# Two steps moved in the order of work: two weight splits ahead of a root on GpSimd, and a hidden layer one chunk later on TensorE

### What does this kernel compute?

```python
x = x + gnn0(layernorm(x), adj)   # masked attention, 8 heads of 16, projection Wo
x = x + ffn0(layernorm(x))        # H = gelu(x @ W1 + b1); softmax gate, top 1 of 8 experts:
                                  # p[e] * (H @ Wd[e] + bd[e]), Wd[e] is 512 x 128
x = x + gnn1(layernorm(x), adj)   # cosine attention on normalised features
x = x + ffn1(layernorm(x))        # top 2 of 8 experts: w[e] * (gelu(x @ W1[e] + b1[e]) @ W2[e] + b2[e])
```

### What was edited?

On GpSimd, chunks 14 and 15 are split before the root "ln2b" and not behind it. On TensorE, `first_hidden(1)` stands behind the sixth group of tile 1's expert products and not behind the fifth.

```diff
-            for c in range(WD_CHUNKS, 14):
+            for c in range(WD_CHUNKS, 16):
                 split(c)
             power("ln2b")
             pool.wait_ge(S["ln2"], 4)
-            for c in range(14, 21):
+            for c in range(16, 21):
                 split(c)
             power("f0")
...
-            experts_tile(1, [(2, rows_back, 1), (4, first_hidden, 1)])
+            experts_tile(1, [(2, rows_back, 1), (5, first_hidden, 1)])
```

### What did one profiled run look like?

The page is one execution under the profiler, slowest core; times in us unless marked ns, Lnnn a source line. Parts: engine busy times, 40 slices in busy tenths (PEclk is TensorE's granted clock), DMA queues, the critical chain, the costliest instruction groups (busy, mean ns, idle before and its releaser), DMA issues.

```text
span 157.2 us, 2672 instructions
## 1 busy us (share of the span) xinstructions
PE 146.8 (93%) x854; PEld 109.6 (70%) x854; DVE 117.4 (75%) x335; ACT 96.3 (61%) x190; POOL 85.2 (54%) x119
## 2 busy tenths in 40 slices
PE   7898699899998999999999979879999999999991
PEld 2356486456685678887778849657888888888891
DVE  3779599666665279759989670854999899998973
ACT  3267468445878885279434368318894966966900
POOL 8879999939997999699576060310000033123030
PEclk9999999999999999999999999999999999999998
DMA  5997648997000956000000000000000000000002
GB/s 169 302 270 209 155 116 259 347 245 288 18 0 10 317 189 224 0 0 0 6 0 0 0 0 4 0 0 0 0 2 6 0 0 0 0 0 4 0 0 67
DMA packets 6925, 12.61 MB, mean 80 GB/s; under 512 B 1088, under 2 KB 1984, under 8 KB 6848
## 3 DMA queue, kind: packets, MB, share of 16 engines
q1 hardware_dynamic: 6224, 11.86, 24.5%
q0 software_dynamic: 288, 0.30, 0.8%
q10 hardware_dynamic: 400, 0.30, 0.7%
HBM read 10.22 MB, written 0.26 MB: 67 GB/s over the span
## 4 chain that ended last, share of the span: by engine, by line
PE 57%; POOL 10%; DVE 9%; DMA 9%; SPq 6%; ACT 3%; issue 3%; POOLq 1%; DVEq 0%; ACTq 0%
PE ps L1245 55%; DMA w_raw<-in_chunks 7%; SPq L326 5%; POOL w_lo L451 2%; DMA x_sb<-in_x 2%; POOL w_lo L452 2%; POOL w_hi L448 2%; POOL bd_st L506 2%; DVE xn L856 1%; ACT big L791 1%; DVE stats L837 1%; POOL root L440 1%; SPq L314 1%; DVE w_hi L1151 1%; POOLq L118 1%
## 5 line engine op out<-in xcount | busy, mean ns | idle before, releaser
L468 POOL TENSOR_TENSOR o_sb<-o_sb,part 128x512 f32<-128x512 f32 x5 | 6.9, 1382 | 40.4 <-DVE part L1192 34.3
L888 DVE CUSTOM_DVE_ANT_0 ps<-ps,mask 128x512 f32<-128x512 f32 x32 | 22.0, 704 | 6.4 <-PE ps L1245 6.2
L791 ACT ACTIVATE big<-ps,early_sb 128x512 f32<-128x512 f32 x32 | 20.8, 684 | 8.3 <-PE ps L1245 8.3
L586 ACT ACTIVATE big<-ps 128x1024 f32<-128x1024 f32 x16 | 16.4, 1027 | 6.7 <-PE ps L1245 6.4
L1245 PE MATMUL ps<-q_st,k_st 128*128 128x256 f32 x64 | 18.2, 374 | 0.0
L1245 PE MATMUL ps<-k_st,q_st 96*128 96x512 f32 x32 | 13.9, 455 | 2.0 <-DMA q_st<-h_lo 1.0
L1245 PE MATMUL ps<-maskT,identb 128*128 128x512 bf16 (+3 forms) x42 | 15.0, 357 | 0.4 <-ACT big L728 0.4
L1245 PE MATMUL ps<-w_hi,h_hi 128*128 128x512 f32 (+1 forms) x36 | 14.1, 391 | 0.0
L1151 DVE TENSOR_TENSOR h_lo<-big,h_hi 128x512 fp32r<-128x512 f32 x16 | 12.6, 810 | 1.3 <-ACT h_hi L799 1.0
L1245 PE MATMUL ps<-w_lo,h_hi 128*128 128x512 f32 (+1 forms) x36 | 13.3, 368 | 0.0
L1245 PEld LDWEIGHTS ps<-q_st,k_st 128*128 128x128 f32 x64 | 12.5, 195 | 0.9
(11 more groups left out here) (258 smaller groups left out, 402.3 us busy)
## 6 DMA issues: line engine op xcount, KB each, us to landing
w_raw<-in_chunks SPq DMA_DIRECT2D x12, 256.0 KB, 7.7
adj_sb<-in_adj SPq DMA_DIRECT2D x4, 256.0 KB, 5.4
k_raw<-in_chunks SPq DMA_DIRECT2D x4, 256.0 KB, 3.1
big<-in_chunks SPq DMA_DIRECT2D x4, 256.0 KB, 3.4
late_sb<-in_late SPq DMA_DIRECT2D x1, 988.5 KB, 9.1
sel<-late_sb SPq DMA_DIRECT2D x1, 512.0 KB, 9.7
q_raw<-in_chunks SPq DMA_DIRECT2D x2, 256.0 KB, 4.2
early_sb<-in_early SPq DMA_DIRECT2D x1, 387.0 KB, 3.4
```

The source lines that it names most:

```text
L586: nc.scalar.activation(big[:, 2 * h:2 * h + 2, :], ps[:, b:b + 2, :], ACT.Exp, scale=DH ** -0.5)\
L791: nc.scalar.activation(whole[:, c, :], ps[:, (c + 1) % 4, :], ACT.Gelu, bias=e_("fb1", i, E * KT)).then_inc(S["h_act"], 1)
L888: nc.vector.tensor_tensor_reduce(out=ps[:, n % 2, :], in0=ps[:, n % 2, :], in1=mask[:, t, :], scale=1.0, scalar=-3e38, op0=ALU.add, op1=AL ...
```

### What were the times without the change?

| what | us or share |
|---|---|
| median of 3 runs | 158.38 (157.38 to 159.07) |
| profiled execution, its own time | 159.07 |
| its span | 157.2 |
| TensorE (PE) busy | 146.8 (93%) |
| VectorE (DVE) busy | 117.4 (75%) |
| ScalarE (ACT) busy | 96.3 (61%) |
| GpSimd (POOL) busy | 85.2 (54%) |
| PE's share of the chain that ended last | 57% |
| mean granted clock of TensorE | 0.996 |

### What was predicted before the run?

The prediction took TensorE to bound the kernel from the attention's second part to the last propagation: 0.4 us at the transposes plus 0.7 at the last GELU, 158.4 + 1.1 = 159.5 us, range 158.4 to 160.3.

### What happened to the run time?

Change in run time: +0.51%.

| what | before | after |
|---|---|---|
| median (lowest to highest), 20 executions each | 157.79 (157.22 to 159.07) | 158.69 (158.19 to 161.77) |
| ratio after / before | | 1.0051, 95% interval 1.0032 to 1.0070 |
| profiled execution, its own time | 159.07 | 158.62 |
| its span | 157.2 | 156.8 |

The change made the kernel slower by 0.5%: 0.0051 x 157.79 = 0.8 us, with an interval of 0.5 to 1.1 us. The ratio leaves out disturbed executions. The profiled execution of the kernel before, 159.07 us, was its slowest of twenty, so the two spans can't be subtracted: the one of after is even 0.4 us shorter. Stretches inside the two traces have to be compared.

The account below looks back on a forecast made before the run.

Parts of the forecast that it names:

- TensorE's chain bounds the kernel there and reaches the end: From the attention's second part to the last propagation, TensorE's matmuls run almost without a gap; its 1.1 us reaches the end.
- The rival: VectorE, combining the experts, sets the later pace; GpSimd hands later roots and norms over sooner: 157.9 us, no own chance.
- two splits ahead of the root use up TensorE's margin at the transposes: Transposes of the second half's normalised tiles: root ln2b after chunks 14 and 15, TensorE stalls about 0.4 us.
- its own delay of 2.3 us: VectorE writes the two normalised tiles at about 67.6 and 67.9 us, 2.3 us later than before.
- a margin of 1.8: TensorE's slack before it comes to the normalised tiles' transposes at 67.42 us, in the kernel before: 1.8 us.
- the prediction's 66.6 us: When GpSimd is free for root ln2b, after four more half subtractions of about 0.70 us for chunks 14 and 15.
- the hidden layer one group later costs 0.7 us at the last GELU: Before tile 2's bias: three 512-column matmuls ahead of first_hidden(1) delay ScalarE's GELU chain, leaving TensorE 0.7 us short of work.
- nothing comes back behind tile 2: After tile 2, TensorE's chain feeds every wait the profile shows; the split chunks' earlier start returns nothing.
- The starting number, 158.4 us: Whole kernel: the time of the kernel before, to which the prediction added its 1.1 us.
- The sum of 1.1 us: At tile 2: 0.4 us stall at the transposes plus 0.7 us for first_hidden(1) moved back.

### What the prediction had right, and the step that failed

The main cause of the outcome: two waits of TensorE, which in the kernel before ran there almost without a gap and whose chain reaches the end. Both together add 1.34 us to the stretch between the first bias matmuls of tile 1 and tile 2 (7.64 to 8.98 us), 0.2 us come back in the next stretch, and the 75.5 us behind it are unchanged. Measured as a whole, the change cost 0.8 us (0.5 to 1.1) and in a second timing 1.2 us (0.6 to 1.7).

- **That TensorE's chain bounds the kernel there and reaches the end: right.** From tile 3's first bias matmul to the end took 75.51 to 75.59 us in all eight traces, though up to 1.4 us of wait were put in ahead of it. The rival, that VectorE sets the later pace and GpSimd's earlier roots make the kernel faster, held for waits that cost TensorE 0.2 us in all, and not for the outcome.
- **That two splits ahead of the root use up TensorE's margin at the transposes: right, but the term was too small.** The prediction had 0.4 us; its own delay of 2.3 us against a margin of 1.8 gives 0.5. With that part of the change alone, the stretch grew by 0.62 us and the kernel took 157.84 against 157.69 us. The root began 1.56 us behind tile 1's first bias matmul, where the prediction's 66.6 us lies 1.45 behind it. In a second trace of the whole change it began 1.39 us behind, and the stall was about 0.2 us shorter: the size depends on when GpSimd comes to the root. With a single split ahead of the root, the stretch was 7.64 us as before: a delay inside the margin is free.
- **That the hidden layer one group later costs 0.7 us at the last GELU: right.** Alone it added 0.69 us to the stretch (158.12 against 157.69 us, ratio 1.0031), and another group later 0.68 more. ScalarE's four GELUs, with casts between them, are a chain of 2.9 us that starts with TensorE's first block, and TensorE's weight load stood waiting 0.3 us at its end already.
- **That nothing comes back behind tile 2, so that the waits reach the end whole: wrong.** This step failed. The prediction put the return at nothing, since TensorE's chain feeds every later wait and the split chunks are needed only much later. But the trace of the kernel before has two waits of TensorE for VectorE in the next stretch, up to tile 3's bias: 0.2 us of weight load for a low part of the hidden layer and 0.4 for the combining of tile 1. That stretch took 8.86 and 8.85 us in the kernel before and 8.63 to 8.68 in all six traces of changed kernels. Of the 0.2 us, 0.15 came at the combining. A wait of TensorE that is put in ahead leaves VectorE time to get ready: with only the hidden layer moved, VectorE ended that combining 15.04 us behind tile 1's first bias matmul, against 15.08 before, and the wait went because TensorE came 0.69 us later. With one split moved and no new wait, it went too, because VectorE was 0.34 us earlier.
- **The starting number, 158.4 us: 0.6 too high, and the larger part of the miss.** It was the median of three executions; over twenty it is 157.8. The forecast of 159.5 us lay 0.8 above the measured 158.69. From the right start, 157.8 + 1.1 would be 158.9; the 0.2 us that are left are less than the two traces of the whole change differ by (1.2 and 0.9 us).
- **The sum of 1.1 us: near the traces' 1.2 and 0.9 us by luck.** The stall at the transposes was put 0.05 to 0.2 us too low, and the return of 0.2 us at nothing; the two errors cancel in whole or in part.

With both splits moved VectorE also got faster at one place, and the traces show how. In the kernel before, the four subtractions that make the low part of the hidden layer took 2.17 us beside GpSimd's splits; with the root behind two more splits GpSimd was idle from 73.58 on and they took 1.61 us. First VectorE and GpSimd in the kernel before:

```profile
74.48 2.17 DVE L937 TENSOR_TENSOR h_lo<-part,h_hi 128x256 fp32r<-128x256 f32 x4
...
74.76 0.94 POOL L452 TENSOR_TENSOR w_big<-big,w_big 128x256 fp32r<-128x256 f32 x1
```

and in the kernel after:

```profile
72.83 0.75 POOL L452 TENSOR_TENSOR w_big<-big,w_big 128x256 fp32r<-128x256 f32 x1
73.25 1.61 DVE L937 TENSOR_TENSOR h_lo<-part,h_hi 128x256 fp32r<-128x256 f32 x4
```

GpSimd's own operation was longer too where they met (0.94 and not 0.75 us). VectorE's longer time follows GpSimd's order and not TensorE's: with only the hidden layer moved the four took 2.15 us, with only the two splits moved 1.62. The Trainium skill's page "SBUF — State Buffer", section "SBUF: two separate sides", says of this that a VectorE operation with two inputs in SBUF and a GpSimd operation that reads SBUF share a pair of ports as an exclusive lock, so that the later one waits for the whole of the other. The trace agrees, with 2.17 against 1.61 us. No run here took GpSimd's work away at that place and left all else. Nor did the 0.2 us need it: with one split moved the four took 2.17 us, with only the hidden layer moved 2.15, and the next stretch was as short (8.64 and 8.66 us) as with both splits moved (8.68).

### What carries over to other kernels?

When one step is delayed, ask by how much the engine that bounds the kernel comes later than the data: one split cost nothing, a second cost 0.6 us. When a producer's block is moved behind other work of its own engine, look at the whole chain that starts from it; if the consumer waits at the end of that chain already, each group of 0.70 us put ahead costs 0.70 us. And subtract what the wait makes ready elsewhere: read the weight loads' idle time, since a wait of 0.2 to 0.4 us stands there and hardly at the matmuls. It is an upper bound: the wait of 0.36 us at a weight load cost the matmuls 0.15 us, the one of 0.20 about 0.04.

### What did the runs show of the hardware that was not expected?

- A VectorE operation of only 128x16 elements took 0.60 us in four traces and 0.27 to 0.31 us in the other four. It started earlier or later beside a GpSimd subtraction, and in all eight it ended 0.06 to 0.08 us behind the start of GpSimd's next one (in the kernel before at 69.26, behind 69.19 us; in the kernel after at 68.04, behind 67.97). Where short operations sit on a chain, the other engine's phase can move it by 0.3 us.
- The same program reached tile 1's first bias matmul at 65.15 us in one execution and at 63.90 in another, with 1.0 against 0.3 us of waiting for one transfer early in the attention, 0.7 of the 1.25 us at most. Behind that point the two traces agree to 0.05 us, up to the end. For changes of half a per cent, stretches inside the traces tell more than whole times.
